# Choosing experts in eight groups with a region per expert, and a reordered start of the second attention

## What was changed

`route` works in eight groups of four tiles: a group's experts are chosen, its ranks are summed on TensorE (running counts enter by `cum`), and its tokens are scattered while later groups are worked on. Each expert has a region of its own of `CAP` = 4352 rows in the DRAM list, and after the last group eight transfers zero 256 rows behind each expert's last row; `experts` reads the regions by `row_base`. The first expert's weights are loaded by SP instead of GpSimd, and split by ScalarE and VectorE instead of GpSimd. In `cross_attention` the setting of `q_stack` moves to ScalarE, the keys of groups 2 and 3 are loaded from ScalarE's queue, the first batch is added and normalised ahead of the bias and row-flag work, the first queries are stored in two halves, and the third batch's work goes between the first maxima.

```diff
+CAP = NT * P + XT
...
 def route(...)
+            load_expert(sp, io, 0, raw, w_in)
             sp.wait_ge(zero_set, 1)
-            per = rows.shape[0] // (4 * P)
-            for i in range(per):
-                sp.dma_start(rows[i * 4 * P:(i + 1) * 4 * P, :]..., zeros[:, :]).then_inc(zeroed, 16)
...
+            sp.wait_ge(w_ready, 1)
+            load_expert(sp, io, 1, raw, w_in)
+            sp.wait_ge(pads_ready, 1)
+            for e in range(E):
+                at = sp.value_load(pad_at[0:1, e:e + 1], ...)
+                sp.dma_start(rows[bass.ds(at, XT), :]..., zeros[:, :]).then_inc(padded, 16)
...
+            def ranks(g):
+                pe.wait_ge(both_ready, g + 1)
...
+                pe.matmul(out[:, :, :], before[:, :], both[:, g * TB:(g + 1) * TB, :], start=True, stop=False)
+                for k in range(TB - 1):
+                    pe.matmul(out[:, k + 1:TB, :], ones[:, :], both[:, g * TB + k:g * TB + k + 1, :].to_broadcast([P, TB - 1 - k, E]),
+                              start=False, stop=False, skip_group_check=True)
+                pe.wait_ge(cum_ready, g + 1)
+                pe.matmul(out[:, :, :], ones[:, :], cum[:, g:g + 1, :].to_broadcast([P, TB, E]), start=False, stop=True).then_inc(rank_ready, 1)
...
+                if t >= TB and t % TB == 2:
+                    ranks(t // TB - 1)
...
+                if t >= 2 * TB and t % 2 == 0:
+                    i = (t - 2 * TB) // 2
+                    w, part = pieces[i]
+                    if i == 0:
+                        act.wait_ge(w_in, 32)
+                    act.copy(part[:, 0, :], w).then_inc(piece_ready if i < len(pieces) - 1 else heads_done, 1)
...
-            load_expert(pool, io, 0, raw, w_in)
-            split_expert(pool, 0, raw, parts, ones, w_in, heads_done, w_ready)
-            pool.wait_ge(w_ready, 1)
-            load_expert(pool, io, 1, raw, w_in)
-            pool.wait_ge(placed, 1)
-            pool.wait_ge(zeroed, 16 * (rows.shape[0] // (4 * P)))
-            for t in range(NT):
-                for j in range(TOPK):
-                    pool.indirect_dma_start(rows, ...place[:, j, t:t + 1]..., xn[:, t, :], None).then_inc(scattered, 16)
+            for g in range(NG):
+                pool.wait_ge(placed, g + 1)
+                for t in range(g * TB, (g + 1) * TB):
+                    for j in range(TOPK):
+                        pool.indirect_dma_start(rows, ...target[:, j, t:t + 1]..., xn[:, t, :], None).then_inc(scattered, 16)
...
+            normalise(0)
+            normalise(1)
+            for g in range(NG):
+                choose(g)
+                count(g)
+                if g + 2 < NG:
+                    normalise(g + 2)
+                position(g)
+                if g >= 2:
+                    low(2 * g - 4)
+                    last = low(2 * g - 3)
...
 def experts(...)
-            total = bound(sp, E)
-            with sp.Fori(0, sp.snap(total + 1)) as g:
-                sp.wait_ge(xtp_ready, g + 1)
-                sp.dma_start(xin[:, :, :], rows[bass.ts(g, XT), :]...).then_inc(x_in, 16)
+            for e in range(E):
+                base = sp.value_load(row_base[0:1, e:e + 1], ...)
+                with sp.Fori(bound(sp, e), bound(sp, e + 1)) as g:
+                    sp.wait_ge(xtp_ready, g + 1)
+                    sp.dma_start(xin[:, :, :], rows[bass.ds(sp.snap(g * XT + base), XT), :]...).then_inc(x_in, 16)
...
 def cross_attention(...)
-        FIRST = [("bo", 0, None), ("rv", 0, None), ("xT0", 0, None), ("xT1", 0, None), ("q0", 0, None), ("q1", 0, None), ("xT0", 1, 2), ("xT1", 1, 3),
-                 ("rv", 1, 5), ("m", 0, 7), ("q0", 1, 11), ("q1", 1, 13)]
+        FIRST = [("xT0", 0, None), ("xT1", 0, None), ("rv", 0, None), ("q0", 0, None), ("q1", 0, None), ("bo", 0, 0), ("xT0", 1, 2), ("xT1", 1, 3),
+                 ("rv", 1, 5), ("m", 0, 7), ("q0", 1, 10), ("q1", 1, 12)]
...
+            load_bias(0, 0)
             sp.wait_ge(set_up, SETUP)
-            for g in range(G):
+            for g in range(2):
                 load_k(g, 0)
+            for c in range(KC):
+                store_half(c)
+                sp.wait_ge(half_stored[c], 16)
+                for g in range(2 * c, 2 * c + 2):
+                    load_q(g, 0)
             load_bias_T(1, 1)
-            load_bias(0, 0)
             for g in range(G - 1):
                 load_v(g, 0)
-            store_q(0)
-            sp.wait_ge(q_stored, 16)
-            for g in range(G):
-                load_q(g, 0)
             store_q(1)
...
         def _(act):
+            for g in range(G):
+                act.activation(q_stack[g]..., ones..., ACT.Copy, scale=0.0).then_inc(set_up, 1)
+            act.wait_ge(set_up, SETUP)
+            for g in range(2, G):
+                load_k(g)
...
         def _(pool):
             for tile in range(TB):
                 gather(2, tile, 0)
-            root(2)
...
             for c in range(KC):
                 split_q(c, first(f"q{c}", 1), 1)
+            root(2)
...
         def _(dve):
-                dve.memset(q_stack[g][:, :, :].bitcast(F32), 0.0).then_inc(set_up, 1)
...
             dve.memset(pr[:, :, :, :], 1.0).then_inc(set_late, 1)
...
             for step in range(4):
+                absorb(0, step, range(TB), 0, 16 * TOPK * TB)
+            deviation(0)
+            normalise(0, 0)
+            dve.wait_ge(w_in, 16 * 5)
...
+            for step in range(4):
                 absorb(1, step, range(TB), 1, 16 * TOPK * TB)
             deviation(1)
             normalise(1, 1)
-            for step in range(4):
-                absorb(2, step, range(TB), 0, 2 * 16 * TOPK * TB)
-            deviation(2)
+            spread = {(1, 0): (0, (0, 1)), (1, 1): (0, (2, 3)), (1, 2): (1, (0, 1)), (1, 3): (1, (2, 3)), (1, 4): (2, (0, 1)), (1, 5): (2, (2, 3)), (1, 6): (3, range(TB))}
             for g in range(2):
                 for r in range(RUNS):
                     maximum(g, r, g)
...
+                    if (g, r) in spread:
+                        absorb(2, *spread[g, r], 0, 2 * 16 * TOPK * TB)
+            deviation(2)
```

More of the change, by code:

```diff
@@ L337, in split_expert @@
                 parts[1][e % 2][:, :, 2 * i:2 * i + 2, :].rearrange("p r a d -> p r (a d)")) for i in range(FC // 2)]
-    pool.wait_ge(w_in, 32 * (e + 1))
+    pool.wait_ge(w_in, 32 * loads)
     for w, part in blocks:
@@ L346, in split_expert, with route @@
     last.then_inc(w_ready, 1)
-def route(nc, io, rows, outs, x, stats, ident, before, ones, iota8, xn, weight, place, tile_at, raw, parts, w_in, heads_done, w_ready):
+def route(nc, io, rows, outs, x, stats, ident, before, ones, iota8, xn, weight, place, tile_at, row_base, raw, parts, w_in, heads_done, w_ready):
     with ExitStack() as ctx:
@@ L366, in route @@
         both = m.sb("both", [P, NT, E])
[L367 removed]
+        held = m.sb("held", [P, NT // TB, E])
+        cum = m.sb("cum", [P, NT // TB + 1, E])
+        ecap = m.sb("ecap", [P, E])
         counts = m.sb("counts", [P, E])
@@ L374, in route @@
         placef = m.sb("placef", [P, TOPK, NT])
+        moved = m.sb("moved", [P, 2, TOPK, NT])
+        target = m.sb("target", [P, TOPK, NT], U32)
         wtmp = m.sb("wtmp", [P, 3, NT])
         xtp = [m.ps(f"xtp{i}", [P, KC, P]) for i in range(2)]
[L377 to L381, removed]
+        lg = [m.ps(f"lg{i}", [P, TB, E]) for i in range(2)]
+        rank = [m.ps(f"rank{i}", [P, TB, E]) for i in range(2)]
+        total = m.ps("total", [P, E])
+        gate_in, zero_set, spare_zeroed, padded = m.sem("gate_in"), m.sem("zero_set"), m.sem("spare_zeroed"), m.sem("padded")
         eps_set, stats_ready, std_ready, rstd_ready = (m.sem("eps_set"), m.sem("stats_ready"),
@@ L385, in route @@
                                                            m.sem("lg_ready"), m.sem("lg_out"))
-        both_ready, sums_ready, diff_ready, exp_ready, placed, scattered = (
-            m.sem("both_ready"), m.sem("sums_ready"), m.sem("diff_ready"), m.sem("exp_ready"), m.sem("placed"), m.sem("scattered"))
-        step, spare_zeroed = m.sem("step"), m.sem("spare_zeroed")
-        block = ctx.enter_context(nc.Block())
+        both_ready, cum_ready, rank_ready, rank_out, total_ready = (
+            m.sem(n) for n in ("both_ready", "cum_ready", "rank_ready", "rank_out", "total_ready"))
+        pads_ready, diff_ready, exp_ready, placed, scattered = (
+            m.sem(n) for n in ("pads_ready", "diff_ready", "exp_ready", "placed", "scattered"))
+        step, piece_ready = m.sem("step"), m.sem("piece_ready")
+        block = ctx.enter_context(nc.Block())
+        pieces = [(raw[0][:, c, i * 4 * P:(i + 1) * 4 * P], parts[0][0][:, :, c, i * 4 * P:(i + 1) * 4 * P])
+                  for c in range(KC) for i in range(2 * F // (4 * P))]
+        pieces += [(raw[1][:, 2 * i:2 * i + 2, :].rearrange("p a d -> p (a d)"),
+                    parts[1][0][:, :, 2 * i:2 * i + 2, :].rearrange("p r a d -> p r (a d)")) for i in range(FC // 2)]
+        NG = NT // TB
```

(132 more changed lines are left out.)

55 lines of the change are left out of this document (28 added, 27 removed).

## The computation

```python
def _L0_ffn_ref(hidden_states, gate_w, gate_up_proj, down_proj):   # TOP_K = 2, E = 8
    x = hidden_states.reshape(-1, H)
    probs = jax.nn.softmax(x @ gate_w.T, axis=-1)
    w, idx = jax.lax.top_k(probs, TOP_K)
    w = w / jnp.sum(w, axis=-1, keepdims=True)
    combine = jnp.zeros((T, E), x.dtype).at[jnp.arange(T)[:, None], idx].add(w)
    def step(acc, inputs):
        gup, dn, ce = inputs
        g, u = jnp.split(x @ gup.T, 2, axis=-1)
        return (acc + ce[:, None] * (jax.nn.silu(g) * u @ dn.T), None)
...
def _L1_xattn_ref(Q, K, V, mask, ...):                             # 16 heads of 16
    q, k, v = ...                                                  # projections with bias
    scores = jnp.einsum('bhqd,bhkd->bhqk', q, k) / jnp.sqrt(jnp.float32(D_K))
    scores = jnp.where(mask[:, None, :, :] == 0, NEG_INF, scores)
    attn = jax.nn.softmax(scores, axis=-1)
    return jnp.einsum('bhqk,bhkd->bhqd', attn, v) ... @ Wo.T + bo

x = x + _L0_xattn_ref(_layernorm(x, axis=-1), ctx_1024, ctx_1024)
x = x + _L0_ffn_ref(_layernorm(x, axis=-1), ...)
x = x + _L1_xattn_ref(_layernorm(x, axis=-1), ctx_1024, ctx_1024, mask_BxSxS2_if1, ...)
x = x + _L1_ffn_ref(_layernorm(x, axis=-1), ...)
```

## The kernel as it stood

| what | us |
|---|---|
| median of 3 runs | 2297.93 |
| the profiled execution's own time | 2304.2 |
| its span | 2302.4 |
| PE busy | 1942.2 (84%) |
| DVE busy | 1319.3 (57%) |
| POOL busy | 925.4 (40%) |
| first normalisation of `route` starts | 124.58 |
| SP issues the 20 zeroing transfers of the list | 121.14 to 144.19 |
| last copy of `experts` ends | 907.77 |
| 16 gathers of the first two batches on POOL | 909.06 to 929.00 |
| normalisation of the first batch ends | 950.19 |

### Its profile

How to read it: one execution, slowest core, us unless ns; L and a number is a source line. 1 busy time by engine, 2 the same in 40 slices (tenths; PEclk the granted TensorE clock), 3 DMA queues, 4 the chain that set the end, 5 groups by cost and what they waited for, 6 DMA issues and landing times. The chain is left out here.

```text
span 2302.4 us, 36898 instructions
## 1 busy us (share of the span) xinstructions
PE 1942.2 (84%) x11425; PEld 1367.6 (59%) x11434; DVE 1319.3 (57%) x2200; ACT 902.1 (39%) x1546; POOL 925.4 (40%) x881
## 2 busy tenths in 40 slices
PE   4860199999999997269999999763999999999997
PEld 2660199999999997023333333361566666666664
DVE  6841045455445544379899987673455555455554
ACT  4620033333333332026666666440233333333332
POOL 0056736236335601345555333241244444444443
PEclk9955599999999998579999999855999999999999
DMA  6573233233233223334444444333333443443332
GB/s 228 201 299 125 88 123 124 73 123 123 82 129 123 69 69 98 116 88 123 133 133 135 117 115 112 106 147 89 87 84 99 101 111 93 102 112 88 99 92 73
DMA packets 161138, 266.92 MB, mean 116 GB/s; under 512 B 26150, under 2 KB 75894, under 8 KB 157746
## 3 DMA queue, kind: packets, MB, share of 16 engines
q1 hardware_dynamic: 116546, 185.44, 28.1%
q0 software_dynamic: 15328, 44.61, 5.9%
q10 hardware_dynamic: 29216, 36.26, 4.8%
HBM read 129.92 MB, written 79.50 MB: 91 GB/s over the span
## 5 line engine op out<-in xcount | busy, mean ns | idle before, releaser
L1207 DVE TENSOR_REDUCE ca_negmax<-ca_na 128x2 f32<-128x1024 f32 x272 | 330.5, 1219 | 42.2 <-PE ca_na L935 39.8
L1057 ACT ACTIVATE ca_pr<-ca_st 128x512 f32<-128x512 f32 x512 | 279.3, 600 | 131.6 <-PE ca_st L949 130.1
L680 DVE TENSOR_TENSOR ex_h<-ex_up,ex_sg 128x512 f32<-128x512 f32 x136 | 93.9, 691 | 307.5 <-ACT ex_sg L643 199.5
L1914 DVE TENSOR_REDUCE sa_negmax<-sa_na 128x1 f32<-128x512 f32 x272 | 175.7, 678 | 117.8 <-PE sa_na L1701 117.6
L935 PE MATMUL ca_na<-ca_k_stack,ca_q_stack 64*128 64x512 f32 x544 | 211.8, 467 | 23.8 <-DVE ca_negmax L1207 21.1
L603 PE MATMUL ex_gp<-ex_xp,moe_gu_p 128*128 128x256 f32 x1632 | 222.5, 286 | 1.6 <-DVE ex_xp L666 1.4
L949 PE MATMUL ca_st<-ca_q_stack,ca_k_stack 64*128 64x512 f32 x512 | 205.7, 462 | 18.1 <-ACT ca_pr L1057 17.4
L616 PE MATMUL ex_yp<-moe_dn_p,ex_hp 128*128 128x256 f32 x1632 | 209.3, 286 | 12.4 <-DVE ex_hp L670 12.4
L603 PE MATMUL ex_up<-ex_xp,moe_gu_p 128*128 128x256 f32 x1632 | 218.5, 283 | 0.0
L616 PEld LDWEIGHTS ex_yp<-moe_dn_p,ex_hp 128*128 128x128 f32 x1632 | 198.8, 191 | 16.7 <-DVE ex_hp L670 16.7
L603 PEld LDWEIGHTS ex_gp<-ex_xp,moe_gu_p 128*128 128x128 f32 x1632 | 206.0, 192 | 3.3 <-DVE ex_xp L666 1.8
(11 more groups left out here) (298 smaller groups left out, 3521.3 us busy)
## 6 DMA issues: line engine op xcount, KB each, us to landing
sa_q<-sa_qh SPq DMA_DIRECT2D x140, 128.0 KB
sa_k<-sa_kh SPq DMA_DIRECT2D x140, 128.0 KB
ex_raw_m<-masks ACTq DMA_DIRECT2D x34, 512.0 KB, 3.7
moe_gu_raw<-gateupT POOLq DMA_DIRECT2D x8, 2048.0 KB, 8.1
ca_k_stack<-cross_k SPq DMA_DIRECT2D x216, 64.0 KB
ca_q_stack<-cross_q SPq DMA_DIRECT2D x216, 64.0 KB
expert_rows<-rt_zeros SPq DMA_DIRECT2D x20, 512.0 KB, 15.6
cross_q<-ca_qp SPq DMA_DIRECT2D x10, 1024.0 KB, 5.1
```

The costliest lines, as they stand in the source:

```text
L1057: act.activation(pr[:, s // HG % 2, s % HG, :], st[s % 2][:, :], ACT.Exp, scale=DK ** -0.5).then_inc(exp_done, 1)
L1207: dve.tensor_reduce(negmax[:, g % 2, 1 - r % 2, :, r // 2], na[r % 2][:, :, :], AX.X, ALU.max, negate=True).then_inc(max_done, 1)
L1914: dve.tensor_reduce(negmax[:, par, h, t:t + 1], na[s % 2][:, :], AX.X, ALU.max, negate=True).then_inc(max_done, 1)
```

## A guess before measuring

The prediction took two serial chains with TensorE idle as the cost, GpSimd's scatter issue staying the limit in the choice of experts. Gains of 43 + 29 = 72 us gave 2298 to 2226 us, 8 times in 10 between 2207 and 2247.

## Timing with the edit

New time over old: 0.972, so faster.

| | before | after |
|---|---|---|
| median, us | 2300.3 (8 runs, 2296.37 to 2304.84) | 2235.18 (8 runs, 2233.24 to 2239.55) |
| profiled execution, own time / span, us | 2304.2 / 2302.4 | 2236.06 / 2234.0 |

The ratio is 0.972 (95% interval 0.9708 to 0.9732): 65 us less. 2226 us was forecast, with 2207 to 2247 as the range.

A forecast was written before the change was run, and what follows sets the result against it.

The forecast's parts named there:

- The choice of experts: 43 us less: Choice of experts: scatters start after one group of four tiles, experts' first matmul at 227.5 instead of 271.5; gain 43 us.
- GpSimd was forecast to be the limit: Choice of experts: a group's VectorE and TensorE work takes 7 to 8 us, its eight scatters on GpSimd 10.1 us.
- The first scatter was put near 14 us behind the first normalisation: Choice of experts: seven tiles, choice, ranks and places take some 14 us after 124.58, so first scatter near 139.
- three register loads ahead of the first expert tile: Before the first expert tile: these loads return about 1 us of the gain in the choice of experts.
- The second attention: 29 us less: Start of second attention: about 35 us earlier, less 6 us for the third batch's work between the maxima: 29 us.
- the first maximum of the scores was to come about 35 us earlier: Second attention: first score from 974.30 to about 957, maxima starting with the scores; about 35 us earlier.
- the third batch's work between the maxima was to cost 6 us: Second attention: absorbing the third batch between the score maxima takes 6 us off the 35 us gain.
- The first batch's gathers were put 13 us behind the start of the stage: Second attention: first batch's gathers land near 921, GpSimd free for the root at 929, tiles normalised near 933 instead of 950.
- The maxima were to start with the scores: Second attention: maxima start with the scores, first score near 957; before, VectorE spent until 992.69 on the third batch.
- The way to the other side: Both stages: handshakes over 16 us per group, third batch stalls maxima by 29 us: 2300 us; same 0.02, slower 0.03.

## Review

### Why the prediction was right, and by how much it was off

The kernel went from 2300.3 to 2235.18 us, 65 us less; 72 us less was forecast, 43 from the choice of experts and 29 from the start of the second attention. The main cause is that the 64 scatters of normalised tokens to the experts' regions, which GpSimd issues at 1.27 us each, now run while later groups of tokens are still being chosen. With GpSimd made to wait for the last of the eight groups, and all else as changed, the kernel took 2281.36 us: 46.2 us of the gain are gone, and the stage, from the start of `route` to the experts' first matmul, took 152.5 us, about as long as the 151.3 us before the change (106.7 us with the overlap).

*The choice of experts: 43 us less, measured 44.6 in the two profiles and 40.6 by the medians of a kernel with this part alone, its second attention as before.* Right in mechanism and size. GpSimd was forecast to be the limit, since a group was put at 7 to 8 us of VectorE's and TensorE's time against the 10.1 us of its eight scatters. A group took 6.8 us on the mean (its rows' places were ready at 138.72 us for the first group and at 186.54 us for the eighth). The first scatter was put near 14 us behind the first normalisation; it came 12.1 us behind it (127.14 to 139.20 us). One price that the forecast left out is small: the scatters' issue, from first to last, took 82.1 us beside the busy VectorE, against 79.8 before. The 1 us that it charged for three register loads ahead of the first expert tile does not show: the experts' first matmul came 8.2 us behind the start of the last scatter, and 8.5 us before the change.

*The experts' stage: no change was forecast.* It took 636.6 us before and 636.8 after. In the trace of before, TensorE was busy for 614.9 of its 636.6 us; the earlier start moved it as a whole.

*The second attention: 29 us less, measured 21.0 in the profiles (109.4 us to 88.4 from its start to the first exponential of its softmax) and 24 by the medians.* The mechanism was right and this is the term that was mis-sized, in both its parts: the first maximum of the scores was to come about 35 us earlier and came 30.8 us earlier, and the third batch's work between the maxima was to cost 6 us and they grew by 9.8. With the third batch's work put back ahead of the maxima, VectorE again stood 11.09 us for its gather and the first exponential came 8.5 us later (the kernel took 2239.94 us, 4.8 us more by the medians); the early first batch and the loads that go with it are left with the other 12.5 us. The 8 us that are missing from the 29 have these places in the trace:

- The first batch's gathers were put 13 us behind the start of the stage; VectorE could add them only 18.6 us behind it. The forecast counted the issue of the batch's own eight gathers and some 2 us of landing, but the last of them, issued by 876.8 us, landed only by 884.8. In that time the DMA engines were nearly always busy. The 2 us were low even for the kernel before, where the first two batches' gathers landed 3.6 us behind their issue in the median and 5.1 at most. The part of this that reached the normalised tiles was about 2.5 us (27.4 us after the start instead of 24.9), because GpSimd's step of the normalisation, the root, was due only at 20.9 us anyway.
- The maxima were to start with the scores, but waited for VectorE: the first score's matmul started 50.8 us after the stage's start, 2 us behind its forecast, and VectorE was busy with the second batch until 53.9 us. That batch's work starts behind TensorE's second projection of the queries, which took 3.78 us instead of the 1.98 us of before, at half the granted clock, and its addition took 5.29 us instead of 3.13, because it now ran beside GpSimd's splitting of the queries. These 1.8 and 2.2 us and the first item are more than the 4 us by which the first maximum missed its forecast (53.8 us after the stage's start instead of about 49.6); the rest was made up elsewhere on the way. The level of the clock was luck and not the change's doing: of the six profiles two had the full clock there, the one before the change and the one with the third batch's work put back, and four had half, among them the unchanged second attention behind the new choice of experts.
- The maxima and what goes between them grew by 9.8 us, not by 6. TensorE waited 4.48 us in their midst for the second batch's transposed bias, which the change had moved behind the query loads on SP's queue. With the two early bias loads issued right behind the keys, the wait was gone, the maxima took 29.6 us instead of 34.6, and the kernel 2229.1 us (2225.48 to 2230.09), 6.1 us less. This cause is shown, at 5.0 us; without it the maxima grew by 4.8 us, within the forecast's 6.

Which of the early transfers (the keys, which now start 5.2 us instead of 9.5 us after the stage's start and on two queues, the bias, the weights, the second batch's gathers) delays the first gathers stays open: moving the bias loads behind the keys won back 0.9 us of it, and the keys on one queue, or later, were not tried.

*The way to the other side, over 16 us of handshakes between VectorE and TensorE for each group, did not come about.* VectorE waited for the ranks of the eight groups for 7.6 us in all, at most 2.1 us at a time, and TensorE's one listed wait for a group's choice was 2.4 us.

Waits in the choice of experts after the change (engine, line, what it waited for: us in total, times, longest us), of VectorE for the ranks, then of TensorE:

```profile
DVE rt_pos L540 <- PE rt_rank L443: 7.6, 8, 2.1
```

```profile
PE ex_xtp L665 <- PEq L355: 43.5, 1, 43.5
PE rt_xtp L451 <- DVE all_xn L508: 9.2, 1, 9.2
PE rt_rank L438 <- DVE rt_both L527: 2.4, 1, 2.4
```

The 43.5 us are the scatters that are still left behind the choice: TensorE has nothing to do from about 186 us until the experts start at 229.47.

### What to carry to other kernels

When one engine issues a long row of transfers at a fixed pace after a computation, price the computation per group against the pace per group: a group was chosen faster here (6.8 us) than it was sent (10.1 us), so all but the first group's computation disappeared behind the row, and what remains is the row itself. The engine that issues the row must also be free that early. A gather's landing, in a prologue in which every queue starts at once, should be priced with the other transfers of those microseconds, not with its own latency. When loads are reordered for the sake of one chain, look for the consumer of the load that was moved back: here it lay in the middle of the next stage, and undoing its wait of 4.5 us was worth 5.0 of the 6.1 us that the better order won. And a piece of filler work that is moved away can bring two other pieces side by side: an addition on VectorE grew from 3.13 to 5.29 us that way.

### What the runs showed of the hardware

Scatters issued by GpSimd got longer beside some of VectorE's instructions. GpSimd's line and VectorE's in `route` after the change:

```profile
159.99 1.45 POOL L488 DMA_INDIRECT expert_rows<-all_xn,rt_target  x1 [0.30 <-DVE rt_target L546]
161.75 0.96 POOL L488 DMA_INDIRECT expert_rows<-all_xn,rt_target  x1 [0.31 <-issue]
```

```profile
159.24 0.41 DVE L546 CAST rt_target<-rt_placef 128x8 uint32<-128x8 f32 x1
159.32 1.28 DVE L551 TENSOR_TENSOR moe_gu_p<-moe_gu_raw,moe_gu_p 128x512 fp32r<-128x512 f32 x2
```

The scatter that starts within VectorE's pair of subtractions of two SBUF tiles took 1.45 us, the next 0.96; the same is seen at 166.82, 173.65 and 186.79 us (1.44, 1.45 and 1.35 us), each beside such a pair. The Trainium skill, "GPSIMD Engine Reference", section "Specifications", says that GpSimd shares its SBUF interfaces with VectorE and contends with instructions that have two SBUF inputs; the trace agrees, at about 0.45 us for such a scatter, though not for every one: of the six pairs in this stage, the one at 152.50 us has a scatter of 1.16 us behind its start, and the scatter at 180.46 us, beside the pair at 179.89, took 0.96.

VectorE got slower beside GpSimd too. The second batch's eight additions before and after the change, then GpSimd's splitting of the queries after it:

```profile
967.15 3.13 DVE L1172 SCALAR_TENSOR_TENSOR all_x<-ca_got,all_weight,all_x 128x256 f32<-128x256 f32 x8
```

```profile
909.22 5.29 DVE L1275 SCALAR_TENSOR_TENSOR all_x<-ca_got,all_weight,all_x 128x256 f32<-128x256 f32 x8
909.38 1.45 POOL L1185 TENSOR_TENSOR ca_qp<-ca_qf,all_ones 128x512 fp32r<-128x512 f32 x1 [2.02 <-DVE ca_qf L1324]
910.91 1.33 POOL L1188 TENSOR_TENSOR ca_qp<-ca_qf,ca_qp 128x512 fp32r<-128x512 f32 x1
```

Before, memsets of 5.1 us stood ahead of the additions, from 962.14 us on, and GpSimd had finished splitting at 964.02 us; the change moved the memsets to an earlier place. All four profiles in which the two overlap show 5.28 or 5.29 us, and the two in which they do not show 3.13.

In the first microseconds of the second attention the DMA engines are busy nearly all the time after the change, and its gathers land late. Mean busy share of the 16 DMA engines in 40 slices, after (866 to 890 us), then before (908 to 932 us), in tenths:

```profile
DMA  0039977698899999999999999999999999999784
```

```profile
DMA  0169977665899956157755677687858477857725
```

With keys, biases and gathers issued on three queues the engines have no gap from about 872 to 888 us; before, with the keys on one queue and started 4.3 us later in the stage, they had many. That this load delays the gathers fits the times but was not shown by a run. The Trainium skill, "DMA: Bandwidth & Descriptors", section "Queues, rings and completion order", says that the queues of SP and ScalarE each have one ring on each of the same 16 engines and no engines of their own; the trace agrees in that, from 866 to 890 us after the change, SP's queue took 42.6%, GpSimd's 34.3% and ScalarE's 14.8% of the time of these 16 engines.

The same four matmuls of the second query projection took 1.98 us before the change and 3.78 us after it. Stretches by start:end, length, busy time and instructions of PE, PEld, DVE, ACT and POOL, granted clock, DMA share and GB/s, first the stretch ahead of the projection and the projection before, then the same after:

```profile
950.30:958.50 8.20, 5.98 (x12) 2.60 (x12) 0.74 (x1) 1.17 (x2) 0.00 (x0) 0.53 0.00 0
958.50:960.60 2.10, 1.98 (x4) 0.68 (x4) 0.02 (x2) 0.00 (x0) 1.93 (x2) 1.00 0.00 0
```

```profile
893.80:904.70 10.90, 7.47 (x15) 3.03 (x16) 1.58 (x4) 1.17 (x2) 0.00 (x0) 0.50 0.00 0
904.70:908.50 3.80, 3.77 (x8) 1.24 (x12) 0.00 (x0) 0.00 (x0) 2.52 (x2) 0.50 0.05 19
```

(The last window also catches the start of the next matmuls.) TensorE had been busy for about seven tenths of the stretch ahead in both kernels, and had the 2.4 GHz level in one and the 1.2 GHz level in the other: 1.8 us on a serial chain. The level goes with neither version of the code: with only the choice of experts changed, the projection took 3.78 us, and in the changed kernel with the third batch's work put back ahead of the maxima 1.98 us.
